# Graph layer on one core: three edge groups gathered from raw node features, target sums kept in three planes

## The chip, the cores and the metric

The kernel runs on one core of one Trainium2 chip. The metric is device time in microseconds (us) of one launch; lower is better. All data are float32.

## The reference, cut to what matters

A graph of 3125 nodes (160 features: 64 scalars `x0`, 32 three-vectors `x1`) and 53125 edges sorted by target. Each edge takes the mapped features of its source node, weights them, and adds the result to its target node.

```python
h = relu(edge_basis @ W_fc1 / sqrt(10)) * sqrt(2)          # 10 -> 100, per edge
w0, w1, w2, w3 = split(h @ W_fc2 / sqrt(100), [64, 64, 32, 32])
l0 = x0 @ W_l1_0 * a / 8;  l1 = einsum('nud,uw->nwd', x1, W_l1_1) * a / sqrt(32)
y0, y1 = l0[src], l1[src];  e0, e1 = edge_attr[:, :1], edge_attr[:, 1:4]
m0 = w0 * y0 * e0                                          # 64
m1 = (w1 * y0)[:, :, None] * e1[:, None, :]                # 64 x 3
m2 = (w2 * e0)[:, :, None] * y1                            # 32 x 3
m3 = w3 * einsum('eud,ed->eu', y1, e1) / sqrt(3)           # 32
s0..s3 = segment_sum(m0..m3, dst) / 4
out = concat(x0 @ W_si0 .. + 0.5 * (s0 @ W_l2_00 + s3 @ W_l2_10) .., the same for vectors)
return layernorm(x + out)
```

The map `l` is linear in a node's row, so mapping rows first and gathering them afterwards gives the same as gathering raw rows and mapping them.

## The kernel before, in words

The edges are cut into 104 groups of 512 (4 tiles of 128 edges, an edge per partition). The kernel is one launch with five instruction streams (PE, DVE, ACT, POOL, SP), each a queue in program order, tied by semaphores.

**The start (`first_pass`).** SP and ACT load the weights and the transposed node features; PE maps the 25 node blocks in seven quads (L330, L332), DVE and ACT scale them into `l_sb` (L361, L271), and SP stores them to the DRAM table `l_table` (L244). Then DVE, with two pairs of small PE matmuls (L336, L339), finds the first target of every group (`base_b`), since a group's targets fall in a window of 40 nodes. POOL meanwhile makes constants and zeroes `sums`, five planes of 128 x 3200 (L308). DVE zeroes `basis` (L354), whose matmul reads all 128 partitions though 10 hold data. POOL's first table gather waits for all seven stores. DVE's first edge operation waits for the whole of the second `attr` load and of `xin` (2 MB).

**An edge group `i` (`edge_pass`).** POOL issues four indirect DMAs, one per tile, of 128 table rows into slot `i % 4` of `y` (L733), and before group `i >= 4` waits for the products of group `i - 4`. PE runs, in one iteration, the radial layer `h_ps` of group `i + 2` (`radial_in`, L744), the weights `w_ps` of group `i + 1` (`radial_out`, L753), and the sums by target of group `i` (`by_target`, L761 to L766). ACT runs the relu (L830) and `ye = y * e0` (L843). DVE makes the one-hot `mark` (L889), its three weighted copies (L895), the dot product (L912, L919), the products (L928, L936, L938, L949), and adds the summed window of group `i - 1` to `sums` at its base (L964).

Every float32 matmul is two passes on PE, each with its weight load. `by_target` per tile: 128 product columns against the one-hot (40 columns), 64 product columns against the one-hot (into partitions 0 to 63), and the 64 products `w1*y0` against the three weighted copies (120 columns, into partitions 64 to 127). The 32x32 message parts thus land in five planes of `sums`.

**Node blocks (`NodeBlocks`).** Every fourth group from group 11 a block of 128 nodes is complete: `own` (L449, L451) maps its own features, ACT packs two half planes onto free halves (`pack`, L440), `finish` multiplies the planes by the output weights (L455 to L462), and DVE and ACT do the residual and the layernorm. 23 blocks go this way beside the edges, the last two at the end.

Of the kernel before, what the change touches and what calls it, by code (L numbers as in the profile page):

```python
# [60 lines left out]
PLANES = 1 + MARKS  # L61
# [11 lines left out]
A_GROUP = TILES * (1 + DIMS)  # L73
A_FIRST = 8 * A_GROUP

# [32 lines left out]
def gnn(nc, xt, xr, w_in_d, src, dst, attr_in_d, basis_t, out):  # L108
    ctx = ExitStack()
    with ctx:  # L110
# [30 lines left out]
        first_pass(nc, xt, xr, w_in_d, src, dst, attr_in_d, base_b, passes_i, args, node_args)  # L141
# [10 lines left out]
def first_pass(nc, xt, xr, w_in_d, src, dst, attr_in_d, base_b, passes_i, args, node_args):  # L152
# [3 lines left out]
    with ExitStack() as ctx:  # L156
# [27 lines left out]
        turn_ps = s_ps[0:GROUPS, 1, 0:2 * P].rearrange("g (k p) -> g k p", k=2)  # L184
# [8 lines left out]
        dst_in = sem("dst_in")  # L193
        idx_in = sem("idx_in")
# [5 lines left out]
        basis_zero = sem("basis_zero")  # L200
# [10 lines left out]
        s_zero = sem("s_zero")  # L211
# [5 lines left out]
        nodes = NodeBlocks(nc, ctx, "early", node_args)  # L217
        edges = edge_pass(nc, ctx, "first", 0, nodes, args)
# [7 lines left out]
        def _(sp):  # L226
# [7 lines left out]
            sp.dma_start(idx[:], src).then_inc(idx_in, 16)  # L234
            sp.wait_ge(basis_zero, 1)
# [17 lines left out]
        def _(act):  # L253
# [10 lines left out]
            act.activation(first_copy[:, 1:2], first_copy[:, 0:1], ACT.Sqrt)  # L264

# [9 lines left out]
            def scale_weights(ready, *parts):  # L275
                for lo, hi, by in parts:
# [6 lines left out]
            act.wait_ge(self_w_in, 16)  # L283
            scale_weights(node_w_ready, (W_SA, W_SA + R_S, 1.0 / np.sqrt(MUL1)),
                          (W_SA + R_S, W_SB, 1.0 / np.sqrt(MUL0)), (W_SB, W_F1, 1.0 / np.sqrt(MUL1)))
            act.wait_ge(out_w_in, 16)
            scale_weights(node_w_ready, (W_OA, W_ALL, OUT))
            act.wait_ge(attr_first_in, 16)
            act.wait_ge(attr_rest_in, 16)
            act.wait_ge(eps_ready, 1)  # L290
# [3 lines left out]
        def _(pool):  # L294
# [20 lines left out]
        def _(pe):  # L315
# [32 lines left out]
            pe.wait_ge(s_zero, 1)  # L348
# [3 lines left out]
        def _(dve):  # L352
            dve.memset(first_copy[:, 0:1], 0.0).then_inc(first_zero, 1)
            dve.memset(basis[:], 0.0).then_inc(basis_zero, 1)  # L354
# [14 lines left out]

            dve.wait_ge(turned, 1)  # L370
# [19 lines left out]

            dve.wait_ge(const_ready, 5)
# [9 lines left out]

            dve.memset(s_ps[:, :, 0:PLANES * WIN], 0.0).then_inc(s_zero, 1)  # L402

            dve.wait_ge(made, 11)
            dve.wait_ge(attr_first_in, 16)
            dve.wait_ge(attr_rest_in, 16)
            dve.wait_ge(sums_zero, PLANES)
            dve.wait_ge(res_in, 16)
            edges.vector(dve)


class NodeBlocks:
    def __init__(self, nc, ctx, name, node_args):
# [7 lines left out]
        self.packed = sem("packed")  # L421
# [16 lines left out]
    def pack(self, act, b):
        n = slice(b * P, (b + 1) * P)
        act.activation(self.sums[MUL0:P, 1, n], self.sums[MUL0:P, 4, n], ACT.Copy).then_inc(self.packed, 1)  # L440
        act.activation(self.sums[0:MUL0, 3, n], self.sums[MUL0:P, 2, n], ACT.Copy).then_inc(self.packed, 1)
# [12 lines left out]
    def plain(self, pe, b):  # L454
        pe.matmul(self.bank(b)[:, 0:P], self.sums[:, 0, b * P:(b + 1) * P], self.w[:, W_OA:W_OB],  # L455
                  start=False, stop=False, skip_group_check=True)

    def packs(self, pe, b):
        w, o, block = self.w, self.bank(b), slice(b * P, (b + 1) * P)
        pe.matmul(o[:, R_S:FEAT], self.sums[:, 1, block], w[:, W_OB:W_OC], start=False, stop=False,  # L460
                  skip_group_check=True)
        pe.matmul(o[:, 0:R_S], self.sums[:, 3, block], w[:, W_OC:W_ALL], start=False, stop=True,  # L462
                  skip_group_check=True).then_inc(self.o_made, 1)

    def finish(self, pe, b):
        pe.wait_ge(self.packed, 2 * (b + 1))
        self.plain(pe, b)
        self.packs(pe, b)
# [9 lines left out]
    def product_last(self, pe):  # L478
        for b in range(EARLY, BLOCKS):
            self.plain(pe, b)  # L480
        pe.wait_ge(self.low_packed, 1)
        pe.wait_ge(self.high_packed, 1)
        for b in range(EARLY, BLOCKS):
            self.packs(pe, b)

    def pack_low(self, act):
        act.activation(self.sums[0:MUL0, 3, EARLY * P:N_NODES], self.sums[MUL0:P, 2, EARLY * P:N_NODES],
                       ACT.Copy).then_inc(self.low_packed, 1)

    def pack_high(self, dve):  # L490
        dve.tensor_copy(self.sums[MUL0:P, 1, EARLY * P:N_NODES],
                        self.sums[MUL0:P, 4, EARLY * P:N_NODES]).then_inc(self.high_packed, 1)

    def add_input(self, dve, b):
        dve.wait_ge(self.o_made, b + 1)
        if b >= 2:
# [61 lines left out]
def all_blocks(nc, xr, node_args):  # L558
    with ExitStack() as ctx:
# [12 lines left out]
        def _(act):  # L572
            for b in range(EARLY):
                nodes.pack(act, b)
                nodes.root(act, b)
                nodes.scale(act, b)
            nodes.pack_low(act)
# [10 lines left out]
        def _(dve):  # L588
# [7 lines left out]
            nodes.pack_high(dve)  # L596
# [72 lines left out]
def edge_pass(nc, ctx, name, done, nodes, args):  # L669
# [31 lines left out]

    def sync(sp):
# [22 lines left out]
    def gpsimd(pool):  # L725
        for i in range(GROUPS):
            s = i % SLOTS
            if i >= SLOTS:
                pool.wait_ge(prod_ready, (n0 + i - SLOTS + 1) * STEPS)
# [7 lines left out]
    def tensor(pe):  # L737
        def radial_in(i, s, b, first):
# [5 lines left out]
            pe.matmul(h_ps[0:N_RADIAL, :], w[:, W_F1:W_F2], basis[:, s, :], start=True,  # L744
# [12 lines left out]
        def sum_tiles(b, lo, hi):  # L757
# [23 lines left out]
        radial_out(0, 0, True)  # L781
        for s in range(SLOTS):
            radial_in(s + 2, (s + 2) % SLOTS, s % 2, False)
            radial_out(s + 1, (s + 1) % 2, s == 0)
            by_target(s, s % 2, s < 2)
        if loaded:
            for i in range(SLOTS, GROUPS - SLOTS):
                if block_due(i - 1) is not None:
                    nodes.finish(pe, block_due(i - 1))
# [34 lines left out]
    def scalar(act):  # L824
# [8 lines left out]
        def scale_y(i, s, b, first, due=None):  # L833
# [287 lines left out]
```

## Time and profile before

| | |
|---|---|
| median of three runs | 564.58 us (561.23 to 565.76) |
| the profiled execution's own time | 560.22 us |
| its span, first to last instruction | 558.5 us |
| busy share of the span: PE, weight loads, DVE, ACT, POOL | 90%, 73%, 74%, 45%, 74% |
| mean granted TensorE clock | 0.952 of 2.4 GHz |

Busy time counts the union of the intervals in which an engine has an instruction in work. Issuing, waiting and the part of a DMA after its issue are not in it.

### The profile page before, as it was taken

To read this page: it belongs to the slowest core of one execution; us is meant where nothing else is said; L and a number is where in the kernel's file an instruction comes from. 1 tells how busy PE (TensorE), PEld (TensorE's weight loads), DVE (VectorE), ACT (ScalarE), POOL (GpSimd) and SP (SyncE) were. 2 spreads that over 40 slices of the span, in tenths; PEclk is the share of its full clock that TensorE was granted. 3 is DMA by queue.
4 is the path that set the end of the run, shared out by engine and by line. 5 is a ranking of instruction groups with operands and counts; after the bars stand their busy time and mean duration, and the time that the engine had idled before them with its cause. 6 is when DMAs were issued, how large, how long until landed. Compare 5 with 4: busy or idle time off the path is not lost.

```text
span 558.5 us, 11391 instructions
## 1 busy us (share of the span) xinstructions
PE 502.2 (90%) x3872; PEld 408.9 (73%) x3872; DVE 410.9 (74%) x1096; ACT 250.9 (45%) x648; POOL 412.1 (74%) x431
## 2 busy tenths in 40 slices
PE   7689889988998898998999898999989889899892
PEld 7377667876887786877787777877778678787782
DVE  4387777777768777777776876877777776788683
ACT  5244443453554453555345454444444445355440
POOL 9677777777777777777777777777777777777760
PEclk9699998998999899999899997999989999799997
DMA  9923232232332232233233323323223323223220
GB/s 302 321 71 73 71 70 69 70 79 69 79 77 75 71 77 75 71 78 79 69 77 77 76 70 75 76 72 76 76 68 76 77 69 79 74 75 74 74 66 23
DMA packets 31124, 47.12 MB, mean 84 GB/s; under 512 B 8418, under 2 KB 22370, under 8 KB 30922
## 3 DMA queue, kind: packets, MB, share of 16 engines
q0 software_dynamic: 19968, 34.11, 25.0%
q1 hardware_dynamic: 10228, 10.82, 6.1%
q10 hardware_dynamic: 864, 1.41, 0.8%
q8 instruction: 32, 0.52, 0.4%
q14 instruction: 32, 0.26, 0.1%
HBM read 42.20 MB, written 4.10 MB: 83 GB/s over the span
## 4 chain that ended last, share of the span: by engine, by line
PE 88%; issue 7%; POOL 1%; DMA 1%; DVE 1%; SPq 0%; DVEq 0%; ACT 0%; POOLq 0%
PE w_ps L753 25%; PE h_ps L744 19%; PE s_ps L761 18%; PE s_ps L766 12%; PE s_ps L764 7%; PE o_ps L455 2%; POOL y L733 1%; PE o_ps L449 1%; PE o_ps L460 1%; PE o_ps L462 1%; DMA l_table<-l_sb 1%; PE o_ps L451 1%; PE w_ps L318 1%; DMA y<-l_table,idx 0%; PE h_ps L330 0%
## 5 line engine op out<-in xcount | busy, mean ns | idle before, releaser
L733 POOL DMA_INDIRECT y<-l_table,idx x416 | 397.1, 955 | 129.4 <-issue 116.1
L843 ACT ACTIVATE ye<-y,attr 128x160 f32<-128x160 f32 x416 | 163.6, 422 | 131.7 <-DMA y<-l_table,idx 126.9
L753 PEld LDWEIGHTS w_ps<-w,h 100*128 100x128 f32 x832 | 147.3, 197 | 56.6 <-issue 56.6
L753 PE MATMUL w_ps<-w,h 100*128 100x192 f32 x832 | 157.6, 333 | 0.0
L761 PE MATMUL s_ps<-mark,prod 128*128 128x40 f32 x832 | 108.9, 280 | 38.0 <-issue 36.2
L761 PEld LDWEIGHTS s_ps<-mark,prod 128*128 128x128 f32 x832 | 104.3, 194 | 50.0 <-issue 49.8
L830 ACT ACTIVATE h<-h_ps 100x512 f32<-100x512 f32 x104 | 61.9, 595 | 143.8 <-PE h_ps L744 143.8
L744 PE MATMUL h_ps<-basis,w 128*100 128x512 f32 x208 | 122.0, 670 | 3.8 <-DVE s_ps L402 3.1
L766 PE MATMUL s_ps<-mark,prod 128*64 128x120 f32 x832 | 112.3, 280 | 0.0
L912 DVE TENSOR_TENSOR y1e<-y,attr 128x384 f32<-128x384 f32 (+1 forms) x105 | 58.4, 556 | 71.3 <-DMA y<-l_table,idx 56.6
L895 DVE TENSOR_TENSOR mark<-mark,attr 128x480 f32<-128x480 f32 x104 | 68.4, 658 | 40.6 <-DMA y<-l_table,idx 39.8
L766 PEld LDWEIGHTS s_ps<-mark,prod 128*64 128x64 f32 x832 | 87.4, 141 | 0.0
L764 PE MATMUL s_ps<-mark,prod 128*64 128x40 f32 x832 | 70.7, 235 | 0.0
L919 DVE TENSOR_REDUCE dot<-y1e 128x128 f32<-128x384 f32 (+1 forms) x105 | 61.9, 589 | 3.6
L764 PEld LDWEIGHTS s_ps<-mark,prod 128*64 128x64 f32 x832 | 58.2, 141 | 5.1
L938 DVE TENSOR_TENSOR prod<-w_ps,ye 128x384 f32<-128x384 f32 (+1 forms) x105 | 57.2, 545 | 0.0
L936 DVE TENSOR_TENSOR prod<-w_ps,ye 128x256 f32<-128x256 f32 (+1 forms) x105 | 43.6, 415 | 0.0
L928 DVE TENSOR_TENSOR prod<-w_ps,y 128x256 f32<-128x256 f32 (+1 forms) x105 | 43.2, 411 | 0.0
L744 PEld LDWEIGHTS h_ps<-basis,w 128*100 128x100 f32 x208 | 27.8, 174 | 18.8 <-issue 16.4
L889 DVE TENSOR_TENSOR mark<-iota,rel 128x160 f32<-128x160 f32 x104 | 33.0, 317 | 10.9 <-DMA xin<-xr 6.8
L964 DVE TENSOR_TENSOR sums<-sums,s_ps 128x200 f32 x104 | 37.0, 356 | 2.5 <-PE s_ps L766 1.0
L949 DVE TENSOR_TENSOR prod<-w_ps,dot 128x128 f32<-128x128 f32 (+1 forms) x105 | 29.5, 281 | 0.0
(93 smaller groups left out, 216.4 us busy)
## 6 DMA issues: line engine op xcount, KB each, us to landing
y<-l_table,idx POOLq DMA_INDIRECT x416, 2.6
xin<-xr SPq DMA_DIRECT2D x1, 2000.0 KB, 10.9
basis<-basis_t SPq DMA_DIRECT2D x100, 20.0 KB
l_table<-l_sb SPq DMA_DIRECT2D x6, 320.0 KB, 4.3
normed_out<-xin SPq DMA_DIRECT2D x23, 80.0 KB, 1.9
xq<-xt ACTq DMA_DIRECT2D x3, 320.0 KB, 4.7
xq<-xt SPq DMA_DIRECT2D x3, 320.0 KB, 6.1
attr<-attr_in SPq DMA_DIRECT2D x1, 768.0 KB, 5.5
```

The lines of the kernel that those rows point to most:

```text
L733: pool.indirect_dma_start(y[:, s, t, :], None, table, bass.IndirectOffsetOnAxis(ap=idx[:, i * TILES + t:i * TILES + t + 1], axis=0)).then_ ...
L744: pe.matmul(h_ps[0:N_RADIAL, :], w[:, W_F1:W_F2], basis[:, s, :], start=True, stop=True).then_inc(h_made, 1)
L753: mm = pe.matmul(w_ps[:, b, t, 0:W_NUMEL], h[:, b, t, :], w[0:N_RADIAL, W_F2:W_OA], start=True, stop=True)
L761: pe.matmul(s_ps[:, b, 0:WIN], prod[:, b, t, 0:P], mark[:, b, t, 0, :], start=(t == 0), stop=(t == TILES - 1), skip_group_check=True)
L764: pe.matmul(s_ps[0:MUL0, b, WIN:2 * WIN], prod[:, b, t, P:P + MUL0], mark[:, b, t, 0, :], start=False, stop=(t == TILES - 1), skip_group_c ...
L766: mm = pe.matmul(s_ps[MUL0:P, b, 2 * WIN:PLANES * WIN], prod[:, b, t, P + MUL0:PRODUCTS], mark[:, b, t, 1:MARKS, :].rearrange("p k w -> p ...
L830: act.activation(h[:, b].rearrange("k t e -> k (t e)"), h_ps[0:N_RADIAL, :], ACT.Relu, scale=RELU_GAIN / float(np.sqrt(N_BASIS))).then_inc ...
L843: act.activation(ye[:, b, t, :], y[:, s, t, :], ACT.Copy, scale=attr[:, bass.ds(i * A_GROUP + t, 1)]).then_inc(ye_ready, 1)
L895: dve.tensor_tensor(mark[:, b, :, 1:MARKS, :], mark[:, b, :, 0, :].unsqueeze(2).broadcast_to([P, TILES, DIMS, WIN]), e1_of(i, 0, TILES).un ...
L912: dve.tensor_tensor(y1e[:, b, lo:hi].rearrange("p t (d u) -> p t d u", d=DIMS), y[:, s, lo:hi, MUL0:FEAT].rearrange("p t (d u) -> p t d u" ...
L919: dve.tensor_reduce(dot[:, b, lo:hi], y1e[:, b, lo:hi].rearrange("p t (d u) -> p t u d", d=DIMS), AX.X, ALU.add).then_inc(dot_made, 1)
L938: dve.tensor_tensor(prod[:, b, lo:hi, C_W2Y1:C_W3YE].rearrange("p t (d u) -> p t d u", d=DIMS), w2.unsqueeze(2).broadcast_to([P, n, DIMS, ...
```

## The change

1. **Raw groups.** Groups 0 to 2 are gathered from a new input `xg` (raw features with the node attribute, 161 columns) by 12 indirect DMAs on POOL before the table is stored. For each of these groups PE turns the rows (a matmul against the identity, `turn`), DVE and ACT copy the turned rows out of PSUM, PE maps them (`multiply`) and ACT scales them into `raw_y`. Groups 0 and 1 are done ahead of the edge loop, group 2 between its first matmuls; `keep_main` of group 2 stands behind all DVE work of edge group 0. Table gathers begin with group 3.
2. **Three planes.** The third message part with its three weights is summed by two matmuls per tile (80 columns into partitions 64 to 127, 40 columns into partitions 0 to 63), straight to where `pack` put it. `pack` and its activations go; `finish` waits for the DVE add instead. The add is 120 columns wide. Five of the edge weights are kept per edge where three were.
3. **Zeroing.** DVE zeroes two planes of `sums`, POOL and ACT half of the third each. `basis` is not zeroed: its matmul reads 10 partitions. Zeroing `s_ps` goes.
4. **Waits.** `xin` is waited for at the first residual, the second `attr` load at group 8, the output weights' scaling moves behind group 3 on ACT. SP first loads the 12 index columns of the raw groups.

```diff
-PLANES = 1 + MARKS
+PLANES = 3
+E1_KEPT = 2 * DIMS - 1
+RAW = 3
+HALF = NPAD // 2
...
+            early = RAW * TILES
+            sp.dma_start(idx[:, 0:early], src[:, 0:early]).then_inc(idx_first_in, 16)
             sp.dma_start(w[:, 0:W_SA], w_in_d[:, 0:W_SA]).then_inc(node_w_in, 16)
...
+            act.activation(sums[:, PLANES - 1, HALF:], first_copy[:, 0:1].broadcast_to([P, NPAD - HALF]),
+                           ACT.Copy).then_inc(sums_zero, 1)
...
+            for i in range(RAW - 1):
+                nodes.raw.keep_rest(act, i)
+                nodes.raw.keep_y(act, i)
...
-            for k in range(PLANES):
-                pool.memset(sums[:, k, :], 0.0).then_inc(sums_zero, 1)
+            pool.memset(sums[:, PLANES - 1, 0:HALF], 0.0).then_inc(sums_zero, 1)
+            pool.wait_ge(idx_first_in, 16)
+            nodes.raw.gather(pool, xg, idx)
...
+            nodes.raw.turn(pe, 0, most_read)
+            pe.wait_ge(rest_read, QUADS)
             pe.wait_ge(found, 2)
             pe.matmul(turn_ps[:, 0, :], ext[:, 0, :], eye[:], start=True, stop=True)
             pe.matmul(turn_ps[:, 1, :], ext[:, 1, :], eye[:], start=True, stop=True).then_inc(turned, 1)
+            nodes.raw.multiply(pe, 0)
             pe.wait_ge(found, 6)
             pe.matmul(base_ps[:, 0, :], ones[:], diag[:, 0, :], start=True, stop=True)
             pe.matmul(base_ps[:, 1, :], ones[:], diag[:, 1, :], start=True, stop=True).then_inc(spread, 1)
+            for i in range(1, RAW - 1):
+                nodes.raw.turn(pe, i, most_read)
+                nodes.raw.multiply(pe, i)
...
+    def turn(self, pe, i, most_read):
...
+            pe.wait_ge(self.main_kept, i)
+            pe.wait_ge(self.y_made, i * TILES)
+        pe.wait_ge(self.rows_in[i], 16 * TILES)
+        for t in range(TILES):
+            pe.matmul(self.main_ps[:, t * P:(t + 1) * P], self.rows[:, i * TILES + t, 0:P], self.eye[:], start=True,
+                      stop=True)
+        for t in range(TILES):
+            mm = pe.matmul(self.rest_ps[0:MUL1, t * P:(t + 1) * P], self.rows[:, i * TILES + t, P:FEAT], self.eye[:],
+                           start=True, stop=True)
+        mm.then_inc(self.turned, 1)
...
+    def multiply(self, pe, i):
+        pe.wait_ge(self.main_kept, i + 1)
+        pe.wait_ge(self.rest_kept, i + 1)
+        for t in range(TILES):
+            at = slice(t * P, (t + 1) * P)
+            pe.matmul(self.made_ps(t)[:, 0:P], self.main[:, at], self.w[:, W_LA:W_LB], start=True, stop=True)
+            mm = pe.matmul(self.made_ps(t)[:, P:FEAT], self.rest[:, at], self.w[0:MUL1, W_LB:W_LB + MUL1], start=True,
+                           stop=True)
+        mm.then_inc(self.made, 1)
...
-            pe.matmul(h_ps[0:N_RADIAL, :], w[:, W_F1:W_F2], basis[:, s, :], start=True,
+            pe.matmul(h_ps[0:N_RADIAL, :], w[0:N_BASIS, W_F1:W_F2], basis[0:N_BASIS, s, :], start=True,
                       stop=True).then_inc(h_made, 1)
...
+                end = t == TILES - 1
                 pe.matmul(s_ps[0:MUL0, b, WIN:2 * WIN], prod[:, b, t, P:P + MUL0], mark[:, b, t, 0, :], start=False,
-                          stop=(t == TILES - 1), skip_group_check=True)
-                mm = pe.matmul(s_ps[MUL0:P, b, 2 * WIN:PLANES * WIN], prod[:, b, t, P + MUL0:PRODUCTS],
-                               mark[:, b, t, 1:MARKS, :].rearrange("p k w -> p (k w)"), start=False,
-                               stop=(t == TILES - 1), skip_group_check=True)
+                          stop=end, skip_group_check=True)
+                pe.matmul(s_ps[MUL0:P, b, WIN:PLANES * WIN], prod[:, b, t, P + MUL0:PRODUCTS],
+                          mark[:, b, t, 1:DIMS, :].rearrange("p k w -> p (k w)"), start=False, stop=end,
+                          skip_group_check=True)
+                mm = pe.matmul(s_ps[0:MUL0, b, 2 * WIN:PLANES * WIN], prod[:, b, t, P + MUL0:PRODUCTS],
+                               mark[:, b, t, DIMS, :], start=False, stop=end, skip_group_check=True)
...
         radial_out(0, 0, True)
+        if loaded:
+            nodes.raw.turn(pe, RAW - 1, None)
+            nodes.raw.multiply(pe, RAW - 1)
...
                 product_dot(b, 0, TILES, dot_ready, i + 1, prod_ready)
+                if i == 0:
+                    nodes.raw.keep_main(dve, RAW - 1)
```

`keep_main` is a DVE copy of 128 x 512, `keep_rest` an ACT copy of 32 x 512, `keep_y` four ACT activations of 128 x 160.

## Rows read from the trace of the kernel before

**Rows 1.** The chain that ended last, shares of the span by engine

```profile
PE 88%; issue 7%; POOL 1%; DMA 1%; DVE 1%; SPq 0%; DVEq 0%; ACT 0%; POOLq 0%
```

**Rows 2.** Groups of instructions: operation, count | busy us, mean ns | idle before

```profile
L733 POOL DMA_INDIRECT y<-l_table,idx x416 | 397.1, 955 | 129.4 <-issue 116.1
```

**Rows 3.** Waits, whole span: us in total, times, longest

```profile
ACT ye L843 <- DMA y<-l_table,idx: 126.9, 157, 2.3
...
POOL y L733 <- DVE prod L949: 7.0, 23, 0.3
```

**Rows 4.** Timeline of POOL: start us, us; gathers 1, 29 and 416

```profile
18.54 1.14 POOL L733 DMA_INDIRECT y<-l_table,idx  x1 [2.92 <-DMA l_table<-l_sb]
...
53.92 0.95 POOL L733 DMA_INDIRECT y<-l_table,idx  x1 [0.30 <-issue]
...
541.14 0.95 POOL L733 DMA_INDIRECT y<-l_table,idx  x1 [0.30 <-issue]
```

**Rows 5.** Timeline of PE, one group with a node block, 280 to 289 us

```profile
280.12 0.98 PE L761 MATMUL s_ps<-mark,prod 128*128 128x40 f32 x8
...
282.00 1.10 PE L744 MATMUL h_ps<-basis,w 128*100 128x512 f32 x2
282.94 1.47 PE L753 MATMUL w_ps<-w,h 100*128 100x192 f32 x8
284.25 0.38 PE L449 MATMUL o_ps<-w,xq 128*128 128x128 f32 x2
...
284.61 1.06 PE L761 MATMUL s_ps<-mark,prod 128*128 128x40 f32 x8
...
286.57 0.49 PE L455 MATMUL o_ps<-w,sums 128*128 128x128 f32 x2
...
287.29 1.05 PE L744 MATMUL h_ps<-basis,w 128*100 128x512 f32 x2
```

**Rows 6.** Timeline of PE, passes of one group's sums, 35.8 to 37.3 us

```profile
35.84 0.39 PE L761 MATMUL s_ps<-mark,prod 128*128 128x40 f32 x2
36.17 0.25 PE L764 MATMUL s_ps<-mark,prod 128*64 128x40 f32 x1
36.18 0.32 PE L766 MATMUL s_ps<-mark,prod 128*64 128x120 f32 x1
...
36.54 0.29 PE L764 MATMUL s_ps<-mark,prod 128*64 128x40 f32 x2
36.64 0.57 PE L766 MATMUL s_ps<-mark,prod 128*64 128x120 f32 x4
37.14 0.67 PE L744 MATMUL h_ps<-basis,w 128*100 128x512 f32 x1
```

**Rows 7.** Stretches: length, PE, PEld, DVE, ACT, POOL busy, clock, DMA share, GB/s

```profile
18.00:21.00 3.00, 0.50 (x1) 0.41 (x2) 2.13 (x9) 0.80 (x4) 2.08 (x2) 0.50 1.01 403
...
60.00:525.00 465.00, 432.23 (x3358) 350.91 (x3357) 352.52 (x937) 216.52 (x548) 352.42 (x370) 0.96 0.30 74
```

**Rows 8.** Timeline of all engines, the start

```profile
7.73 1.06 PE L330 MATMUL s_ps<-w,xq 128*128 128x128 f32 x8
...
13.01 0.28 DVE L361 TENSOR_TENSOR l_sb<-h_ps,w 128x128 f32<-128x128 f32 x1
...
26.90 1.42 ACT L843 ACTIVATE ye<-y,attr 128x160 f32<-128x160 f32 x4 [0.97 <-DMA y<-l_table,idx]
...
27.16 0.32 DVE L889 TENSOR_TENSOR mark<-iota,rel 128x160 f32<-128x160 f32 x1 [6.81 <-DMA xin<-xr]
...
28.17 0.55 DVE L912 TENSOR_TENSOR y1e<-y,attr 128x384 f32<-128x384 f32 x1
28.22 0.57 ACT L830 ACTIVATE h<-h_ps 100x512 f32<-100x512 f32 x1
...
30.63 0.28 DVE L949 TENSOR_TENSOR prod<-w_ps,dot 128x128 f32<-128x128 f32 x1
...
31.06 1.05 PE L761 MATMUL s_ps<-mark,prod 128*128 128x40 f32 x8 [1.63 <-DVE prod L949]
```

More of the change, by code:

```diff
@@ L105, with gnn @@
 EPS = 1e-5
[L108 removed]
+def gnn(nc, xt, xr, xg, w_in_d, src, dst, attr_in_d, basis_t, out):
     ctx = ExitStack()
@@ L353, in _ @@
             dve.memset(first_copy[:, 0:1], 0.0).then_inc(first_zero, 1)
-            dve.memset(basis[:], 0.0).then_inc(basis_zero, 1)
+            for k in range(PLANES - 1):
+                dve.memset(sums[:, k, :], 0.0).then_inc(sums_zero, 1)
             dve.memset(norm["eps"][:], EPS).then_inc(eps_ready, 1)
@@ L389, in _ @@
                               ALU.subtract).then_inc(made, 1)
+            for i in range(1, RAW - 1):
+                nodes.raw.keep_main(dve, i)
             dve.wait_ge(const_ready, 5)
@@ L429, in __init__ @@
         self.out_made = sem("out_made")
-        self.low_packed = sem("low_packed")
-        self.high_packed = sem("high_packed")
         self.last_made = sem("last_made")
         self.stored = sem("stored")
+        self.res_in = None
     def bank(self, b):
         return self.last_ps if b == BLOCKS - 1 else self.o_ps
[L438 to L441, printed above, removed]
     def own(self, pe, b):
@@ L452, in own, with finish @@
                   start=False, stop=False, skip_group_check=True)
[L454 to L458, printed above, removed]
+    def finish(self, pe, b):
         w, o, block = self.w, self.bank(b), slice(b * P, (b + 1) * P)
+        pe.matmul(o[:, 0:P], self.sums[:, 0, block], w[:, W_OA:W_OB], start=False, stop=False, skip_group_check=True)
         pe.matmul(o[:, R_S:FEAT], self.sums[:, 1, block], w[:, W_OB:W_OC], start=False, stop=False,
                   skip_group_check=True)
-        pe.matmul(o[:, 0:R_S], self.sums[:, 3, block], w[:, W_OC:W_ALL], start=False, stop=True,
+        pe.matmul(o[:, 0:R_S], self.sums[:, 2, block], w[:, W_OC:W_ALL], start=False, stop=True,
                   skip_group_check=True).then_inc(self.o_made, 1)
[L465 to L468, printed above, removed]
     def product(self, pe, b):
@@ L479, in product_last @@
         for b in range(EARLY, BLOCKS):
[L480 to L492, printed above, removed]
+            self.finish(pe, b)
     def add_input(self, dve, b):
         dve.wait_ge(self.o_made, b + 1)
+        if b == 0 and self.res_in is not None:
+            dve.wait_ge(self.res_in, 16)
         if b >= 2:
@@ L700, in loads_of, with y_loads, y_of @@
         return (n0 + i - s) * (16 // SLOTS) + (0 if loaded else 16)
+    def y_loads(i, s):
+        return (n0 + i - s) * (16 // SLOTS) + (0 if loaded and s < RAW else 16)
+    def y_of(i, s):
+        return nodes.raw.y[:, i] if loaded and i < RAW else y[:, s]
     def sync(sp):
@@ L725, in gpsimd @@
     def gpsimd(pool):
-        for i in range(GROUPS):
+        first = RAW if loaded else 0
+        for i in range(first, GROUPS):
             s = i % SLOTS
-            if i >= SLOTS:
+            if i >= first + SLOTS:
                 pool.wait_ge(prod_ready, (n0 + i - SLOTS + 1) * STEPS)
@@ L784, in tensor @@
             radial_out(s + 1, (s + 1) % 2, s == 0)
+            if loaded and s == 1:
+                pe.wait_ge(nodes.raw.y_made, RAW * TILES)
             by_target(s, s % 2, s < 2)
@@ L837, in scale_y @@
             for t in range(TILES):
-                if t == TILES // 2 and due is not None:
-                    pack(due, i - 1)
                 if t == HEAD and loaded and i == GROUPS - 1:
                     nodes.root(act, EARLY - 1)
-                act.wait_ge(y_in[s][t], (n0 + i - s) * (16 // SLOTS) + 16)
-                act.activation(ye[:, b, t, :], y[:, s, t, :], ACT.Copy,
+                if loaded and i < RAW:
+                    act.wait_ge(nodes.raw.y_made, i * TILES + t + 1)
+                else:
+                    act.wait_ge(y_in[s][t], y_loads(i, s))
+                act.activation(ye[:, b, t, :], y_of(i, s)[:, t, :], ACT.Copy,
                                scale=attr[:, bass.ds(i * A_GROUP + t, 1)]).then_inc(ye_ready, 1)
-        def pack(b, added):
-            act.wait_ge(s_added, added)
-            nodes.pack(act, b)
         relu(0, 0, True)
@@ L853, in scalar @@
             scale_y(s, s, s % 2, s < 2)
+            if loaded and s == 0:
+                nodes.raw.keep_rest(act, RAW - 1)
+                nodes.raw.keep_y(act, RAW - 1)
+            if loaded and s == RAW:
+                nodes.scale_weights()
         if loaded:
             for i in range(SLOTS, GROUPS):
+                if i == A_FIRST // A_GROUP:
+                    act.wait_ge(nodes.attr_rest_in, 16)
                 if i + 1 < GROUPS:
@@ L908, in parts @@
                 dve.wait_ge(ye_ready, i * TILES + hi - 1)
-                dve.wait_ge(y_in[s][hi - 1], (i // SLOTS + 1) * 16)
+                if i < RAW:
+                    dve.wait_ge(nodes.raw.y_made, i * TILES + hi)
+                else:
+                    dve.wait_ge(y_in[s][hi - 1], y_loads(i, s))
             else:
```

115 lines of the change are left out of this document (78 added, 37 removed).

## The prediction

> **What bounds the kernel now.** I read the chain that ended last first, and then tested it against the waits. The chain gives PE 88% of the span [rows 1]. That is an attribution to the last link of each step, and by itself it doesn't say that PE is the limit. POOL's group of gathers shows the other side: 416 gathers with 397.1 us busy, and 116.1 us of idle before them that nothing else released [rows 2]. In the timeline, gather 1 starts at 18.54, gather 29 at 53.92 and gather 416 at 541.14 us [rows 4]. So 387 gathers after the 29th take 487.2 us, 1.259 us each, with hardly any wait: all that POOL waited for DVE's last product is 7.0 us [rows 3]. ACT, meanwhile, waited 126.9 us for gathered rows [rows 3]. POOL's queue of gathers is the clock of the loop: 16 gathers, four groups, take 20.1 us.
>
> PE's own need is smaller. From one group's first sum to the next is 284.61 - 280.12 = 4.49 us, in which the block's own features take 0.36 [rows 5]. A plain group is thus 4.13. The block's last products take 287.29 - 286.57 = 0.72 [rows 5]. Four groups need 4 x 4.13 + 0.36 + 0.72 = 17.6 us. From 60 to 525 us the granted clock was 0.96 [rows 7], so 4% of the time, 0.8 us in 20, is lost to the half clock. PE needs 18.4 of POOL's 20.1 us, and stands idle for 465 - 432 = 33 us there [rows 7].
>
> The end of the kernel therefore sits at a fixed distance behind the start of gather 29 (the first of group 7): 541.14 - 53.92, and then 17.4 us of last sums, last blocks and store to 558.5.
>
> **The change in the loop.** *Sums.* Now the eight 64-column passes of L764 start from 36.17 to 36.60, 0.058 apart, and the eight of L766 from 36.18, with four of them still to start at 36.64 when the others are through [rows 6]. The two halves of the array run side by side, each at its own pace. L766 sets it: the fourth to last starts at 36.64, and eight passes at 0.10 (120 columns) fill 0.82 before the next layer's start at 37.14. After the change the lower half has 16 passes per group at 0.058 = 0.93 us; the upper half's eight get shorter (80 columns). That is +0.11 us per group. The bounds are 0 (the longer half is hidden behind something) and 8 x 0.058 = +0.46 (the third matmul runs by itself). I take 0.11, as rows 6 show both halves loading at once. A gain is excluded, since 16 passes on one half exceed the 0.82 of now.
>
> *Shape of the radial matmul.* It reads 10 partitions where it read 128. Where the array's shape changes from 128 to 64 columns, the passes stand 0.21 apart (35.96 to 36.17, the second of the two L761 being 0.11 after the first at 35.84), and the passes before stand 0.11 apart [rows 6]: a change costs 0.10. Whether 10 partitions count as a shape of their own, so that each of these matmuls ends in a further change, no row shows. Bounds 0 and 0.17; I take 0.10 per group. The Trainium skill (TensorEngine Tiling, Key Properties) says that changing the tiling mode, not only the tile, drains the engine, and has modes of 32 rows; by that rule the changes of partitions cost what the change of columns costs, here and for every 32-partition matmul in the start below, and without it both terms would be 0.
>
> Together +0.21 per group, +0.84 per four: 18.4 + 0.84 = 19.3 us on PE beside 20.1 on POOL. The margin shrinks but stays, so gathers still set the pace and the extra 416 matmuls cost nothing visible. If the cover were gone they would cost 0.21 x 97 = 20 us.
>
> *Work taken away.* Packing was on ACT, which waits for gathers; the add's 80 fewer columns are on DVE, which waits for them too. Both are worth 0 in the loop. At the end the packing ran beside PE's plane-0 products; 0, at most -0.4. PE now waits for the DVE add ahead of `finish`, with the next radial layer queued behind it; the add of group `i - 2` stands right behind the products that PE has just summed, so 0, at most 0.3 for each of 23 blocks, within PE's margin.
>
> **The change at the start.** Twelve gathers leave POOL's queue behind the table: 12 x 1.259 = 15.1 us. If nothing else spoke, gather 29 would start at 53.9 - 15.1 = 38.8, or some us later, since the raw gathers (1 MB) share the DMA engines with the table's loads and stores, which are at 1.0 share up to 21 us [rows 7]. But group 7's first gather waits for the products of group 3 in either kernel. Now these are there at about 43, ten us early. So the question is when they come after the change. The chain, at full clock:
>
> - The table's last copy ends at 13.29 [rows 8]; one more issue ahead of the first load: 13.8.
> - Turn: 16 passes. Eight take 8.63 - 7.73, as the L330 row and its end show, 0.11 each [rows 8]: 1.8, and 0.15 for a release (30.91 to 31.06 [rows 8]). Copy of 512 columns: 0.7 (L912 moves 384 in 0.55). Map: 16 passes, 1.95 with its release. Scale: four activations, 1.42 + 0.15 [rows 8]. Group 0 done, with the small matmuls between: 20.2. PE's next turn waits for all of it.
> - Group 1: turn, copy, map, 4.65: 24.8. Then on ACT the scaling and the relu (0.57), 26.9; PE's radial layer and weights of 0.94 and 1.31 [rows 5]: 29.2.
> - Edge group 0: ACT's relu and `ye` to 30.0; DVE's messages take 30.91 - 28.17 = 2.74 [rows 8], started one tile early: 32.4. Only then DVE's copy for raw group 2: 33.1. PE, whose queue holds the next radial layer behind the map of raw group 2, goes on at 33.1: map 1.95, radial 0.94, weights 1.31: first sums at 37.35. Now they start at 31.06 [rows 8].
> - PE then runs back to back, 4.25 a group: sums of group 3 at 50.1, its products 0.5 before. Gather 29 at 49.6, against 53.92: -4.3 us.
>
> To this come three terms that the rows bound only. Rows landing late: now the first `ye` is at 26.90, 8.4 after its gather began at 18.54, with the 2 MB load in front [rows 4, 8]; with 8.4 for the fourth raw gather too (about 7.4) the turn starts 2 later; 0 to +2.0, taken 0.5, since smaller transfers stand in front. The Trainium skill (DMA: Bandwidth & Descriptors, Queues, rings and completion order) has each DMA engine alternate between its queues at packet granularity; by that alone the raw rows would pass the loads and this term be 0. Changes of shape: each map alternates 128 and 32 partitions, seven changes, and each turn two, so some 28 in three raw groups and 5 in the first radial layers: 33 x 0.10 = 3.3, bounds 0 and 5.6. Half clock: now it is at 0.50 from 18 to 21, behind a stretch of little PE work [rows 7]. PE work on the chain is about 14.5 us and stands in pieces between waits, so 0 to +5 (a third of it at half clock), taken 1.5.
>
> Sum: -4.3 + 0.5 + 3.3 + 1.5 = +1.0 us, between -4.3 and 49.6 + 2.0 + 5.6 + 5 - 53.9 = +8.3. What DVE no longer waits for (`xin`, until 27.16 [rows 8]) is inside this: its first message then comes at 29.7. PE enters the loop late by some 9 us against the gathers and makes up 0.8 per four groups, more while it never idles; until then POOL is ahead, and only at group 7 stopped. The zeroing is hidden behind the loads and PE's first quad, for which ACT and DVE wait; uncovered it would put about 1 us ahead of the table's copies.
>
> **The rivals.**
> 1. *The start is as quick as the gathers allow* (-5.7 us or more, to 541.14 - 15.1 + about 4 for the table's delay: -11; some 554 us). For it: 15 us are really off POOL's queue. Against it: the serial chain above, four engines in turn; it would need some of its steps to overlap that wait for one another.
> 2. *PE becomes the bound* (slower). Place: the sums and the radial matmul in each group. Price: 0.46 + 0.17 instead of 0.21. It decides from the point at which four groups cost PE over 20.1: 17.6 + 4 x 0.63 = 20.1, without any half clock. Then the lateness of the start is never made up: first sums of group 3 at 55.4, 25 times 20.1 on, 558 where the last sums now begin to be added at 547: +12, and with today's share of half clock +32. A clock that falls more often because the radial matmul uses ten partitions is the same rival: 1.7 us per 20 more at half would do. For it: no row has such a matmul. Against it: rows 6.
> 3. *The start is slower than its sum*: +5.7 to +8.3, 570 to 573, where shape changes and half clock both stand at their upper ends.
> 4. That the change does less than it says: the 12 gathers are issued early in any case; what can fail is only that they help, which is the forecast.
>
> **How the numbers follow.** The profiled execution took 560.22, the median of three is 564.58, 4.4 more; both kernels are compared at the median. Forecast +1.0: 565.6. Its own range, without the rivals, is -4.3 to +5.7: 560 to 570. Changes under 1% (5.6 us) are about what a measurement of this kernel can't tell from none. Chances: forecast 0.64; rival 1 0.14; rival 2 0.13; rival 3 0.09. So faster by over 1% 0.14, within 1% 0.64, slower by over 1% 0.22. The range leaves out most of rival 1 and the upper part of rival 2: 557 to 577.
>
> **What would show it.** First `by_target` at 38 to 43 us and the first gather of group 7 at 50 to 58, released by a DVE product; from there 1.26 us per gather with few waits, as now; raw gathers from about 4 us; L744 followed by L753 with about 0.1 more between them; the group's sums 0.1 longer. PE idle in the loop falls from 33 us, and later half-clock stretches get fewer. I would be wrong if POOL shows many waits for DVE past group 7 (rival 2), or if the 29th gather starts before 48 (rival 1) or after 60 (rival 3).

## The result, and the profile after

The changed kernel takes 963.62 us (median of four, 960.68 to 966.96) against 563.99 before: a ratio of 1.71, 95% interval 1.700 to 1.719. Forecast were 565.6, at most 577. It is hardly the loop's work that grew; TensorE's mean granted clock is 0.515 of 2.4 GHz where it was 0.952, that is, 1.2 GHz nearly throughout.

The page of the changed kernel: busy shares, the busy tenths and granted clock in 40 slices, the chain by engine, and two groups.

```profile
PE 946.0 (98%) x4800; PEld 760.6 (79%) x4800; DVE 416.4 (43%) x1098; ACT 223.2 (23%) x617; POOL 427.9 (44%) x427
...
PE   7999999999999999999999999999999999999996
...
PEclk9655555555555555555555555555555555555555
...
PE 98%; DMA 1%; DVE 1%; issue 0%; ACT 0%; SPq 0%; DVEq 0%; ACTq 0%
...
L805 POOL DMA_INDIRECT y<-l_table,idx x404 | 413.5, 1023 | 484.9 <-DVE prod L1037 389.5
...
L816 PE MATMUL h_ps<-basis,w 10*100 10x512 f32 x208 | 210.6, 1114 | 0.7 <-ACT h L912 0.7
```

PE is busy 90% or more in every slice but the first and the last, and its clock is 5 tenths in all but the first two. POOL, which waited 7.0 us for DVE's last product [rows 3], waits 389.5 us for it. The chain names PE in both kernels [rows 1]; only now do the waits of the other engines agree with it.

One stretch of the loop, in the columns of [rows 7]:

```profile
60.00:955.00 895.00, 893.24 (x4545) 719.18 (x4542) 389.89 (x1041) 202.85 (x555) 398.08 (x388) 0.50 0.16 41
```

PE idles 1.8 us of 895 and has 1.2 GHz throughout that stretch. The gathers of POOL that answer to [rows 4], and the steps of PE in one group that answer to [rows 5]:

```profile
40.64 0.95 POOL L805 DMA_INDIRECT y<-l_table,idx  x1 [0.30 <-issue]
71.42 1.30 POOL L805 DMA_INDIRECT y<-l_table,idx  x1 [29.83 <-DVE prod L1037]
...
79.65 1.31 POOL L805 DMA_INDIRECT y<-l_table,idx  x1 [3.17 <-DVE prod L1037]
...
917.12 0.94 POOL L805 DMA_INDIRECT y<-l_table,idx  x1 [0.30 <-issue]
```

```profile
479.96 2.02 PE L816 MATMUL h_ps<-basis,w 10*100 10x512 f32 x2
481.91 2.93 PE L825 MATMUL w_ps<-w,h 100*128 100x192 f32 x8
484.63 1.77 PE L833 MATMUL s_ps<-mark,prod 128*128 128x40 f32 x8
...
488.19 2.03 PE L816 MATMUL h_ps<-basis,w 10*100 10x512 f32 x2
```

The radial matmul takes 1.95 where it took 0.94, the weights 2.72 where they took 1.31. A plain group takes 8.23 us on PE, from radial matmul to radial matmul (479.96 to 488.19), about twice 4.13, and the gathers of groups 7 and 8 start as far apart (71.42 and 79.65). The span is 962.4, 403.9 longer: gather 29 starts 17.5 us later (71.42, before 53.92), the 387 behind it take 845.7 where they took 487.2 (+358.5), and the rest 45.3 where it took 17.4 (+27.9).

### The profile page after: what moved, and what is told of

Same layout as the page of the kernel before. It is cut to its first block, busy times and chain, and to the rows that moved or that the text cites. A ratio compares the mean times of both kernels' runs of the same rounds, so it can differ in the third digit from the quotient of the medians.

```text
span 962.4 us, 13220 instructions
## 1 busy us (share of the span) xinstructions
PE 946.0 (98%) x4800; PEld 760.6 (79%) x4800; DVE 416.4 (43%) x1098; ACT 223.2 (23%) x617; POOL 427.9 (44%) x427
## 3 DMA queue, kind: packets, MB, share of 16 engines
q0 software_dynamic: 19968, 34.11, 13.6%
## 4 chain that ended last, share of the span: by engine, by line
PE 98%; DMA 1%; DVE 1%; issue 0%; ACT 0%; SPq 0%; DVEq 0%; ACTq 0%
PE w_ps L825 31%; PE h_ps L816 21%; PE s_ps L833 17%; PE s_ps L839 8%; PE s_ps L837 7%; PE s_ps L842 5%; PE o_ps L542 2%; PE o_ps L535 1%; PE o_ps L545 1%; PE o_ps L543 1%; DMA xq<-xt 1%; PE o_ps L537 1%; PE s_ps L466 0%; PE s_ps L469 0%; PE o_ps L493 0%; PE o_ps L494 0%
## 5 line engine op out<-in xcount | busy, mean ns | idle before, releaser
L805 POOL DMA_INDIRECT y<-l_table,idx x404 | 413.5, 1023 | 484.9 <-DVE prod L1037 389.5
L825 PEld LDWEIGHTS w_ps<-w,h 100*128 100x128 f32 x832 | 251.8, 330 | 159.8 <-issue 159.7
L825 PE MATMUL w_ps<-w,h 100*128 100x192 f32 x832 | 304.5, 547 | 0.0
L816 PE MATMUL h_ps<-basis,w 10*100 10x512 f32 x208 | 210.6, 1114 | 0.7 <-ACT h L912 0.7
L833 PEld LDWEIGHTS s_ps<-mark,prod 128*128 128x128 f32 x832 | 198.7, 334 | 0.2
L833 PE MATMUL s_ps<-mark,prod 128*128 128x40 f32 x832 | 187.5, 401 | 0.0
L837 PE MATMUL s_ps<-mark,prod 128*64 128x40 f32 x832 | 174.6, 310 | 0.0
L842 PE MATMUL s_ps<-mark,prod 128*64 128x40 f32 x832 | 172.3, 308 | 0.0
L839 PE MATMUL s_ps<-mark,prod 128*64 128x80 f32 x832 | 168.3, 361 | 0.0
L837 PEld LDWEIGHTS s_ps<-mark,prod 128*64 128x64 f32 x832 | 134.1, 222 | 8.2
L842 PEld LDWEIGHTS s_ps<-mark,prod 128*64 128x64 f32 x832 | 138.8, 227 | 0.0
L926 ACT ACTIVATE ye<-y,attr 128x160 f32<-128x160 f32 x404 | 138.6, 416 | 0.0
L839 PEld LDWEIGHTS s_ps<-mark,prod 128*64 128x64 f32 x832 | 117.7, 206 | 0.0
L816 PEld LDWEIGHTS h_ps<-basis,w 10*100 10x100 f32 x208 | 42.2, 260 | 11.1 <-ACT h L912 2.4
L1016 DVE TENSOR_TENSOR prod<-w_ps,y 128x256 f32<-128x256 f32 (+1 forms) x102 | 42.7, 418 | 5.0
## 6 DMA issues: line engine op xcount, KB each, us to landing
xin<-xr SPq DMA_DIRECT2D x1, 2000.0 KB, 13.6
```

Of the source, the lines that this page charges most:

```text
L805: pool.indirect_dma_start(y[:, s, t, :], None, table, bass.IndirectOffsetOnAxis(ap=idx[:, i * TILES + t:i * TILES + t + 1], axis=0)).then_ ...
L816: pe.matmul(h_ps[0:N_RADIAL, :], w[0:N_BASIS, W_F1:W_F2], basis[0:N_BASIS, s, :], start=True, stop=True).then_inc(h_made, 1)
L825: mm = pe.matmul(w_ps[:, b, t, 0:W_NUMEL], h[:, b, t, :], w[0:N_RADIAL, W_F2:W_OA], start=True, stop=True)
L833: pe.matmul(s_ps[:, b, 0:WIN], prod[:, b, t, 0:P], mark[:, b, t, 0, :], start=(t == 0), stop=(t == TILES - 1), skip_group_check=True)
L839: pe.matmul(s_ps[MUL0:P, b, WIN:PLANES * WIN], prod[:, b, t, P + MUL0:PRODUCTS], mark[:, b, t, 1:DIMS, :].rearrange("p k w -> p (k w)"), s ...
L842: mm = pe.matmul(s_ps[0:MUL0, b, 2 * WIN:PLANES * WIN], prod[:, b, t, P + MUL0:PRODUCTS], mark[:, b, t, DIMS, :], start=False, stop=end, s ...
```

## The experiments

Theory A: the radial matmul on 10 partitions keeps the clock down. Theory B: the raw start or the third sum matmul does. The times of a_full, b_k10, p_full and the three kernels at the end are medians of 4 to 12 runs; every other kernel has a single run. before had 562 to 564 beside each. A clock is the mean of one run, the profiled one.

**a_full**, the changed kernel with a full-height radial matmul.

```diff
+            pool.memset(basis[:], 0.0).then_inc(basis_zero, 1)
...
-            pe.matmul(h_ps[0:N_RADIAL, :], w[0:N_BASIS, W_F1:W_F2], basis[0:N_BASIS, s, :], start=True,
+            pe.matmul(h_ps[0:N_RADIAL, :], w[:, W_F1:W_F2], basis[:, s, :], start=True,
```

> The changed kernel with one thing undone: the radial matmul reads all 128 partitions again (118 of them zero, zeroed once by POOL after its half plane). Theory A, the radial matmul on 10 partitions is what keeps the granted clock at half: the clock is back at 0.93 to 0.98, POOL's gathers set the pace again at 1.26 us each, and the time is 555 to 567 us. Theory B, it is the raw start (PE enters the loop cold and never recovers) or the third sum matmul per tile: the clock stays at 0.51 and the time at about 960 us.

571.48 us, clock 0.956, ratio to before 1.017 (1.009 to 1.025). The clock is A's: this one line holds the clock down. The time is above A's range, so the rest of the change costs 8.6 us by itself. Its POOL and its PE:

```profile
41.54 0.94 POOL L808 DMA_INDIRECT y<-l_table,idx  x1 [0.30 <-issue]
58.41 1.30 POOL L808 DMA_INDIRECT y<-l_table,idx  x1 [15.93 <-DVE prod L1040]
...
549.86 0.95 POOL L808 DMA_INDIRECT y<-l_table,idx  x1 [0.30 <-issue]
```

```profile
19.62 0.49 PE L496 MATMUL o_ps<-w,raw_main 128*128 128x128 f32 x2 [0.17 <-DVE raw_main L480]
20.04 0.40 PE L497 MATMUL o_ps<-w,raw_rest 32*128 32x32 f32 x2
20.38 0.49 PE L496 MATMUL o_ps<-w,raw_main 128*128 128x128 f32 x2
...
38.00 0.49 PE L496 MATMUL o_ps<-w,raw_main 128*128 128x128 f32 x2 [1.83 <-DVE raw_main L480]
...
42.60 2.03 PE L819 MATMUL h_ps<-basis,w 128*100 128x512 f32 x2
44.42 2.07 PE L828 MATMUL w_ps<-w,h 100*128 100x192 f32 x8
46.32 0.42 PE L836 MATMUL s_ps<-mark,prod 128*128 128x40 f32 x3
```

The gather of group 7 is ready 15.9 us early and waits for the products of group 3, as the chain of the start had it; but it starts at 58.41, 4.5 after before's. First sums are at 46.32, and one tile's pair of maps takes 0.76 (19.62 to 20.38) where four passes of one shape, 0.11 apart [rows 8], would take 0.45.

**b_k10**, the kernel before with only that line changed the other way.

```diff
-            pe.matmul(h_ps[0:N_RADIAL, :], w[:, W_F1:W_F2], basis[:, s, :], start=True,
+            pe.matmul(h_ps[0:N_RADIAL, :], w[0:10, W_F1:W_F2], basis[0:10, s, :], start=True,
```

> The kernel before with one thing changed: the radial matmul reads 10 partitions. Everything else, the five planes and the table start included, is as before. Theory A: clock 0.51 to 0.55, a plain group takes PE about 8.2 us, and the time is 920 to 980 us. Theory B: clock 0.95 as before and 559 to 570 us.

696.72 us (659.55 to 732.32), clock 0.679 in the profiled run of 732.32. A's direction, but neither theory's time or clock: the clock comes back and falls again.

```profile
20.00:260.00 240.00, 238.76 (x973) 181.03 (x973) 108.22 (x272) 58.58 (x159) 126.94 (x124) 0.50 0.19 54
270.00:384.00 114.00, 112.89 (x884) 88.10 (x882) 91.54 (x244) 55.16 (x148) 87.11 (x88) 1.00 0.28 73
```

PE is busy 99% of both stretches, at half clock in the first and at full in the second.

**b_both**: with five planes, the full-height radial matmul and then the ten-partition one into the same bank.

> The kernel before with each group's radial matmul on 128 partitions followed by the same matmul on 10 partitions, which overwrites it. If what matters is that work on many rows of the array is missing (A1), nothing is missing here: full clock, PE has 0.95 us more a group, becomes the bound with some 5.3 us, 575 to 600 us. If a matmul on 10 partitions lowers the clock by itself, through its shape (A2): clock about 0.5, some 9.8 us a group, 1000 to 1150 us.

685.13 us, clock 0.892: half from 18 until 158 us, full from there to 670. Both expectations are missed. A2 is out in the form stated, since PE runs at full clock for over 500 us with the ten-partition matmul in every group. But A1 is not borne out either: nothing is missing here, 128 rows get their work as before, and the ten-partition matmul added to it still goes with 140 us of half clock at the start where before has 10. Its timeline at full clock shows what a change of shape costs:

```profile
302.68 1.10 PE L744 MATMUL h_ps<-basis,w 128*100 128x512 f32 x2
303.71 1.10 PE L745 MATMUL h_ps<-basis,w 10*100 10x512 f32 x2
304.74 1.57 PE L754 MATMUL w_ps<-w,h 100*128 100x192 f32 x8
```

1.03 for each against 0.94 [rows 5]: 0.09 per change.

**b_k64, b_k96, b_k32**: the same line with 64, 96 and 32 partitions.

> The kernel before with the radial matmul on 64 partitions (54 of them zero). If only a matmul on a single 32-row strip holds the clock down, the clock is 0.95 and the time 560 to 568 us. If the clock follows how many rows are in work, the clock is between, 0.6 to 0.9, and the time 600 to 850 us.

> The kernel before with the radial matmul on 96 partitions. If the clock follows the number of rows in work, this is nearer to before than 64 partitions were (0.774, 662 us): clock 0.85 to 0.95, 565 to 620 us. If only the full height of 128 rows counts in full: like b_k64, clock 0.75 to 0.8, 650 to 680 us.

> The kernel before with the radial matmul on 32 partitions, which fill the one strip of rows of which ten partitions use ten. If data rows count: clock and time between b_k10 (0.68, 697 us median) and b_k64 (0.774, 662 us). If the zero data in them counts for nothing, or the strip is what counts: as b_k10, 660 to 735 us.

Results are in the table below. b_k64 came as "between" had it and b_k96 as its first expectation; b_k32 (631.04 us, 0.801) missed both of its own, above b_k64 in clock and not below.

**p_full and p_k10**: the changed kernel without its raw groups, with 128 and with 10 partitions.

```diff
-RAW = 3
+RAW = 0
...
-            nodes.raw.gather(pool, xg, idx)
...
-            nodes.raw.turn(pe, 0, most_read)
...
-            nodes.raw.multiply(pe, 0)
```

> The changed kernel without its raw groups (all 104 groups gathered from the table, as before) and with the radial matmul on 128 partitions: what is left is the three planes, the shared zeroing and the later waits. If a_full's 8.6 us over before lie in the raw start, as its trace says (group 7's first gather at 57.65 against 53.92, then gathers of 1.4 us): first gather at 17 to 19, group 7 at about 53, last gather near 541, 560 to 565 us, clock 0.95. If they lie in the third sum matmul: PE short of time, 568 to 575 us.

> The same kernel without raw groups, with the radial matmul on 10 partitions. The changed kernel kept the half clock for good (963 us), the kernel before with 10 partitions came back to full clock twice (660 to 732 us). If the third sum matmul takes away what let it come back: clock 0.51 to 0.55, 930 to 980 us. If the raw start does: clock 0.6 to 0.75, 650 to 760 us.

p_full: 564.26 us, ratio 1.0046 (1.0001 to 1.0091). Three planes, shared zeroing and later waits win nothing, and most of a_full's loss is the raw start's: all 8.6 us by the medians, some three quarters by the ratios (1.017 and 1.0046). Six of its ten runs lie at 562.6 to 564.5, four at 569.2 to 570.0; the profiled one is of the latter and its last stretch is at half clock:

```profile
541.00:560.00 19.00, 17.42 (x123) 16.57 (x122) 9.27 (x34) 2.84 (x7) 2.85 (x4) 0.52 0.10 23
```

p_k10: 947.84 us, 0.510. The half clock needs no raw start: with three planes and ten partitions the clock never comes back.

**p_k64, p_k96, p_both** are p_full with 64 and 96 partitions, and with both matmuls.

> Three planes, no raw groups, the radial matmul on 64 partitions. With five planes 64 partitions gave a clock of 0.774 and 662 us. If the third sum matmul takes away part of what the clock needs (p_k10 0.51 against b_k10 0.68): 0.5 to 0.65, 720 to 950 us. If it matters only beside ten partitions: 0.75 to 0.8, 650 to 680 us.

> Three planes, no raw groups, 96 partitions. Five planes with 96 gave 0.922 and 565.7 us. If three planes leave less margin for the clock: 0.6 to 0.85, 600 to 800 us; if the margin is enough at 96 rows: 0.90 to 0.95, 563 to 572 us.

> p_full with each radial matmul on 128 partitions followed by the same on 10. With five planes this gave 0.892 with half clock until 158 us and 685 us. If the ten-partition matmul is merely work that doesn't count, the full one beside it lifts the clock here too: 0.75 to 0.95, 600 to 800 us. If with the third sum matmul any ten-partition matmul holds the clock: 0.5, 1050 to 1120 us.

All three came as one of their expectations had it: p_k64 as its first (0.508, 947.32 us), p_k96 as its second (0.903, 571.15), p_both as its first (0.892, 687.95).

**b_k10_less and b_k10_more** part the two halves of the new sums. b_k10_less leaves the third direction of the `w1*y0` messages out of the sums, so its output is wrong by that; b_k10_more sums the last 40 columns a second time, into columns that nobody reads.

```diff
 # b_k10_less
-                mm = pe.matmul(s_ps[MUL0:P, b, 2 * WIN:PLANES * WIN], ... mark[:, b, t, 1:MARKS, :] ...
+                mm = pe.matmul(s_ps[MUL0:P, b, 2 * WIN:(PLANES - 1) * WIN], ... mark[:, b, t, 1:DIMS, :] ...
 # b_k10_more, behind the 120-column matmul
+                mm = pe.matmul(s_ps[0:MUL0, b, PLANES * WIN:(PLANES + 1) * WIN], prod[:, b, t, P + MUL0:PRODUCTS],
+                               mark[:, b, t, DIMS, :], start=False, stop=(t == TILES - 1), skip_group_check=True)
```

> The kernel before with 10 partitions and the wide matmul cut to 80 columns, with no third matmul: the third direction of the w1*y0 messages is left out of the sums. If the shrinking of the wide matmul keeps the clock at half: 0.5 to 0.55, 900 to 980 us. If the additional matmul does: as b_k10 or better, 0.65 to 0.8, 630 to 740 us.

> The kernel before with 10 partitions and one more sum matmul per tile: the wide one keeps its 120 columns, and its last 40 are summed once more into unused columns of the lower half, which nobody reads. If it is the additional short matmul that keeps the clock from coming back (three planes with ten: 0.51, five planes with ten: 0.68): 0.5 to 0.55, 900 to 980 us. If it is that the wide matmul shrank from 120 to 80 columns: as b_k10, 0.65 to 0.75, 650 to 740 us.

All of them together:

| sums per tile, columns | radial rows | run | mean clock | us |
|---|---|---|---|---|
| 40, 40, 120 | 128 | before | 0.952 | 564 |
| | 96 | b_k96 | 0.922 | 565.66 |
| | 64 | b_k64 | 0.774 | 661.62 |
| | 32 | b_k32 | 0.801 | 631.04 |
| | 10 | b_k10 | 0.679 | 696.72 |
| | 128 and 10 | b_both | 0.892 | 685.13 |
| 40, 40, 80, 40 | 128 | p_full | 0.929 | 564.26 |
| | 96 | p_k96 | 0.903 | 571.15 |
| | 64 | p_k64 | 0.508 | 947.32 |
| | 10 | p_k10 | 0.510 | 947.84 |
| | 128 and 10 | p_both | 0.892 | 687.95 |
| 40, 40, 80 | 10 | b_k10_less | 0.51 | 886.55 |
| 40, 40, 120, 40 | 10 | b_k10_more | 0.62 | 800.12 |

The clock of b_k10 is that of its slowest run, 732.32 us (the other three have 0.708 to 0.766), and p_full's that of a run of 570.02. In the one run of b_k10_less the half clock lasts from 18 us to the end, at the clock expected, though its 886.55 us lie below the range; it does less work than b_k10 and takes 190 us longer. All four runs of b_k10 were faster than that, by 154 us or more, so the wide matmul's 40 lost columns, beside ten partitions, are enough to keep the clock down longer, and in this run for good. The additional matmul doesn't hold it for good: b_k10_more has full clock from 130 to 304 us, and missed both expectations. Whether it makes the return less likely can't be told from one run, as b_k10's own four runs differ by 73 us. Nor can 64 be ranked against 32 rows. With 64 rows the three planes alone carry the clock from 0.774 to 0.508. The stretch of b_k10_less that answers to the second of [rows 7]:

```profile
60.00:870.00 810.00, 810.00 (x3608) 631.53 (x3606) 388.67 (x1011) 214.12 (x585) 400.94 (x384) 0.50 0.18 44
```

One rival is that a PE which never idles is held at half by that alone. p_both and p_k10, which differ in the full-height radial matmul, settle it; both are busy all of 140 us, the first at full clock and the second at half:

```profile
500.00:640.00 140.00, 140.00 (x1156) 100.11 (x1155) 92.08 (x249) 49.77 (x137) 99.72 (x99) 1.00 0.27 66
500.00:640.00 140.00, 140.00 (x712) 113.29 (x712) 60.44 (x162) 32.23 (x88) 65.57 (x64) 0.50 0.16 43
```

What parts the kernels is not whether the clock falls, but how long it stays down. Read in steps of 2 us, before, b_k10, b_both and p_k10 all fall at 16 to 18 us, where PE mostly waits (0.50 us of work from 18 to 21 in before [rows 7]). before is back at 26 us, b_both at 158, b_k10 at 268, and p_k10 and b_k10_less never. Two rows of before:

```profile
24.00:27.00 3.00, 3.00 (x10) 2.25 (x9) 0.00 (x0) 0.70 (x2) 2.39 (x3) 0.58 0.58 184
27.00:30.00 3.00, 2.43 (x12) 1.63 (x10) 2.70 (x7) 2.75 (x8) 2.08 (x4) 1.00 0.26 67
```

In the loop of before the clock falls eight more times between 60 and 525 us and is back after 2 to 8 us each time. The falls in the loop last 4 to 14 us in b_k96, 12 to 48 in b_k32, 132 in b_k64 and 66 and 144 in b_k10. Each is one run.

**a3_fix, a2_fix, a1_fix**: can the raw start pay? Three, two and one raw group, with the loads and zeroing in another order and a full-height radial matmul.

```diff
+            load_x(0)
+            act.dma_start(idx[:, 0:early], src[:, 0:early]).then_inc(idx_first_in, 16)
...
-            for k in range(PLANES - 1):
-                dve.memset(sums[:, k, :], 0.0).then_inc(sums_zero, 1)
+            dve.memset(sums[:, 0, :], 0.0).then_inc(sums_zero, 1)
...
+            dve.memset(sums[:, 1, :], 0.0).then_inc(sums_zero, 1)
             dve.wait_ge(made, 11)
```

> a_full (three raw groups, 128 partitions in the radial matmul) with its start put in another order: the first indices go on ACT's queue behind the first feature load, and DVE zeroes the second plane after the window bases, not ahead of the table. If the late table (last copy 16.6 us where before has 13.3) is a cause of a_full's lateness: last copy at 13.3 to 14, first sums at 41 to 43 where a_full has 45.6, group 7's first gather at 53 to 55, 565 to 569 us. If the raw chain alone is what holds group 7 up: no change, 570 to 573 us.

> The same with two raw groups. One turn, copy and map (7.4 us in a_full) leave the chain and four gathers go back behind the table. First sums at 34 to 37, group 7's first gather at 46 to 50 against 53.9 before: 556 to 561 us, faster than before. If raw groups cost more than their gathers whatever their number: 563 to 570 us.

> a3_fix with one raw group, all of whose steps stand ahead of the edge loop; 128 partitions in the radial matmul. By the theory that a raw group costs the start its turn, copy, map and scaling in a row and wins 5.0 us of gathers: first sums at 31 to 34, group 7's first gather at 49 to 51 against 53.9 in before, 558 to 562 us. If waiting for the raw rows and for a clock that falls meanwhile eats it: 562 to 567 us.

a3_fix 576.60 (ratio 1.024, 1.020 to 1.027), a2_fix 566.95 (1.006, 1.003 to 1.010), a1_fix 562.06 (1.000, 0.997 to 1.003). a3_fix lies above both of its ranges, a2_fix in its second, a1_fix on the border of its two. The table was on time in a3_fix and a2_fix, the last copy ended at 13.6 and 13.0, and it helped nothing: a3_fix has first sums at 48.1 and group 7's gather at 60.2, after a start with half clock from 30 to 40 us. In a2_fix PE stood waiting for the raw rows, and had the half clock behind the wait (0.57 from 15.4 to 17.2; the same eight passes took 1.16 in a_full):

```profile
12.11 0.39 PE L352 MATMUL w_ps<-w,xq 128*128 128x128 f32 x2
15.38 1.80 PE L470 MATMUL s_ps<-eye,raw_rows 128*128 128x128 f32 x8 [2.88 <-DMA raw_rows<-xg,idx]
```

First sums came at 41.6 and group 7's gather at 57.5 in a2_fix. In a1_fix group 7's gather starts at 51.91, 2.0 before before's, and the last at 539.73 against 541.14: the trace of one run shows 1.4 us of gain, and the times, which differ by more from run to run, show none. No version beats before.

## Why the prediction was wrong

**The step that failed is the loop's sum for PE**: "18.4 + 0.84 = 19.3 us on PE beside 20.1 on POOL", with the 0.96 of the granted clock taken over from before ("0.8 us in 20") as if it belonged to the chip. It belongs to what the array is given, as the one line of a_full shows. Rows 7 show 0.96 for a PE that was busy 93% of the stretch; after the change it is busy 99.8% at 0.50. The price of the radial matmul's 10 partitions was asked as time per matmul (0.10 forecast, 0.09 measured in b_both) and not as what it does to the clock of everything else. Four groups cost PE, at half clock, 4 x 8.23 = 32.9 us and the node block, where 19.3 were forecast and POOL needs 20.1. So gathers didn't set the pace, PE did. Both signs of being wrong that were named appeared: POOL waits for DVE long past group 7, and gather 29 starts after 60, at 71.42.

**Rival 2 named the place and the point**, four groups over 20.1 us, and even this cause in a clause. It had 0.13 and a price of +12 to +32, since the clause had a clock that falls more often, for a little more time at half; the runs show one that falls much as before and doesn't come back. That a PE which never idles could stay at half was not thought of; the sum even expected fewer half-clock stretches from less idling. The Trainium skill (TensorE: Matmul & The Clock Gate, Why this matters for your kernels) says that keeping TensorE continuously busy brings it to its full clock. Here p_k10 and b_k10_less differ from it, PE busy 100% of 840 and 810 us at 0.50, and the measurement decides. What the chip counts stays open: rows and columns were varied in two kinds of matmul only, the added rows always held zeros, and b_both shows that full rows beside a ten-partition matmul don't bring the clock back at once.

**The sums**: +0.11 a group, lower half as the longer one, came as +0.09. In a_full the 16 lower passes stand 0.06 apart and the stretch from the first of them to the next radial layer is 1.06 us (304.02 to 305.08), before 0.97:

```profile
304.02 0.25 PE L840 MATMUL s_ps<-mark,prod 128*64 128x40 f32 x1
...
304.86 0.29 PE L845 MATMUL s_ps<-mark,prod 128*64 128x40 f32 x2
...
305.08 0.67 PE L819 MATMUL h_ps<-basis,w 128*100 128x512 f32 x1
```

That three planes, beside ten partitions, would keep the clock down longer was missed. Packing, add and zeroing at 0: right within what p_full can tell.

**The start** is seen in a_full, and its chain was right in its links. Its size, +1.0, was not: gather 29 at 58.41 against 54.9 forecast, first sums at 46.3 against 42.7. The last table copy ends at 16.6, not 13.8 (+2.8, where the forecast allowed 0.5: PE waits 1.54 us for the second feature load, until 8.39, and has a clock of 0.58 from 9 to 12; in the changed kernel itself the copy ends at 15.2). Rows landing late: 0 there, not 0.5. Changes of shape in three maps: a map of four pairs takes 4 x 0.76 where one shape would take 1.8, so 3 x 1.2 = 3.6 against 3.3 for all changes. Half clock: 38.0 to 46.3 takes 8.3 us where the steps add up to 5.3 at full (3.0, 0.94 and 1.31), 3.0 against 1.5. "As now" for the gathers behind was wrong by 4.2 us: 549.86 - 58.41 = 491.4 against 487.2. The changed kernel itself, partly at half clock from 22 us on, has its first sums at 49.7.

## What to carry to other kernels

The granted clock is a result of the kernel, to be forecast like any other term: before a matmul is made shorter in partitions or narrower in columns because the padding looks wasted, ask what share of the array's work it was, and look at the granted clock of a trial. Padding with zeros to full height cost one memset here and was worth 390 us (963.62 against 571.48). When work is moved off the pacing queue into a start, add up the serial chain that it builds in other engines: twelve gathers less on POOL put turn, copy, map and scaling ahead of the first sums, which came at 46.3 in a_full against 31.1.

## What the runs showed of the hardware

- A PE busy in 98 to 100% of a stretch can stay at 1.2 GHz for over 900 us (the changed kernel, p_k10), and of two such kernels the one with less work may be the slower (b_k10_less 886.55, b_k10 696.72).
- In b_k10, b_k32 and b_k64 the clock came back by itself, first after some 148 to 252 us of half clock, and fell again; what tips it was not found.
- Zeros in rows 10 to 127 are enough for the clock: before has 0.952 and a_full 0.956 with 118 rows of zeros in the radial matmul. Data in these rows was not tried.
- Gathers issued while the start's loads ran landed after 5.6 us (median of a_full's 12 raw ones), later ones after 2.6.
- In a_full, a3_fix and a2_fix, once POOL had waited for DVE, one gather in every 4.2 us took 1.4 us on POOL in place of 0.95, seven times in a row; in a1_fix two did. The cause was not tried.
